# A fused encoder on one Trainium2 core: two PSUM banks of the expert stage emptied by two engines

## What was changed

The sum of a block is put together by three engines. VectorE's `finish(F)` keeps only the first addition (bank `QB[0]` and the residual into `RES`). ScalarE copies bank `QB[1]` into a new buffer `RQ` in SBUF, behind its Relu pair of step `4F+5` (for block 0 behind that of step 7). GpSimd then adds `RQ` to `RES`, in front of its residual addition for block `F+2`. `token_major(F)` waits for that sum and stands one step later in VectorE's list, behind `weigh(4F+6)`. TensorE's first third-layer matmul of a block waits for both, `res` and `res_q`. The last block keeps the two additions of VectorE, the second of them at the start of `token_major`. `RQ` lies in the memory of `LI`, which nothing else uses in this stage.

```diff
+        RQ = [LI[:, 0:512], LI[:, 512:1024]]
...
             for F in range(2 * G):
-                after(pool, b["res"], 2 * F - 3)
+                after(pool, b["res"], F - 1)
                 nc.gpsimd.tensor_tensor(rowsof(R1[F % 2]), rowsof(HH[:, HC * F:HC * F + HC]),
                                         BOW.unsqueeze(1).to_broadcast([P, 2, T]), ALU.add).then_inc(b["res_a"], 1)
+                if F > 0:
+                    pool.wait_ge(b["res"], F)
+                    pool.wait_ge(b["res_q"], F)
+                    nc.gpsimd.tensor_tensor(RES[(F - 1) % 2], RES[(F - 1) % 2], RQ[(F - 1) % 2], ALU.add)\
+                        .then_inc(b["res_sum"], 1)
...
+                F = t // EP - 1
+                if t % EP == 1 or t == N_AHEAD:
+                    act.wait_ge(b["l3_mm"], F + 1)
+                    after(act, b["res_sum"], F - 1)
+                    nc.scalar.activation(RQ[F % 2], QB[1][:, :], ACT.Identity).then_inc(b["res_q"], 1)
...
                 if p == 0:
-                    after(pe, b["res"], 2 * F)
+                    after(pe, b["res"], F)
+                    after(pe, b["res_q"], F)
...
                 nc.vector.tensor_tensor(RES[F % 2], QB[0][:, :], R1[F % 2], ALU.add).then_inc(b["res"], 1)
-                dve.wait_ge(b["res"], 2 * F + 1)
-                nc.vector.tensor_tensor(RES[F % 2], QB[1][:, :], RES[F % 2], ALU.add).then_inc(b["res"], 1)
 
             def token_major(F):
-                dve.wait_ge(b["res"], 2 * F + 2)
+                if F < 2 * G - 1:
+                    dve.wait_ge(b["res_sum"], F + 1)
+                else:
+                    dve.wait_ge(b["res"], F + 1)
+                    nc.vector.tensor_tensor(RES[F % 2], QB[1][:, :], RES[F % 2], ALU.add).then_inc(b["res"], 1)
+                    dve.wait_ge(b["res"], F + 2)
                 after(dve, stored[F % 2], 64 * (F // 2))
...
-                if t == EP + 1:
+                if t == EP + 2:
                     token_major(0)
...
-                if t % EP == 1:
+                if t % EP == 2:
                     token_major(t // EP - 1)
```

More of the change, by code:

```diff
@@ L233, in build @@
             "lg_mm", "mx", "nmx", "ex", "rc", "wn", "wb", "w_mm", "w_out", "wt_mm", "wt_out", "bo_mm", "bo_out",
-            "ws_out", "l1_mm", "h1", "l2_mm", "h2", "hw", "l3_mm", "res_a", "res", "tr_out")}
+            "ws_out", "l1_mm", "h1", "l2_mm", "h2", "hw", "l3_mm", "res_a", "res", "res_q", "res_sum", "tr_out")}
         stored = [sem("b_stored0"), sem("b_stored1")]
```

## The computation

```python
h = tok(x)                                   # 8 rounds of a recurrence over the batch's neighbours
h = h + attn(layernorm(h))                   # a gated linear recurrence with normaliser and rms norm
h = h + ffn(layernorm(h))

def ffn(x):                                  # 8 experts, all of them on every position
    w = softmax(mean(x, axis=0) @ Wr + br)   # one weight for each position and expert
    h = relu(bn(einsum('bfd,edh->bfeh', x, W1) + b1))
    h = relu(bn(einsum('bfeh,ehk->bfek', h, W2) + b2))
    y = einsum('bfeh,ehd->bfed', h, Wo) + bo
    return einsum('bfed,fe->bfd', y, w)
```

## Where the time went without the edit

| What | Value |
|---|---|
| Median of 3 runs | 651.35 us (648.98 to 654.53) |
| Profiled execution | 656.66 us |
| its span from first to last instruction | 654.9 us |
| PE busy | 594.1 us (91%) |
| DVE busy | 438.4 us (67%) |
| ACT busy | 343.4 us (52%) |
| POOL busy | 128.8 us (20%) |
| expert stage's regular part (blocks 1 to 14) | from about 491 us to 641.56 us |
| TensorE's mean granted clock | 0.95 |

### Its profile

How to read it: one execution, slowest core, us unless ns; L and a number is a source line. 1 busy time by engine, 2 the same in 40 slices (tenths; PEclk the granted TensorE clock), 3 DMA queues, 4 the chain that set the end, 5 groups by cost and what they waited for, 6 DMA issues and landing times.

```text
span 654.9 us, 11761 instructions
## 1 busy us (share of the span) xinstructions
PE 594.1 (91%) x4715; PEld 231.9 (35%) x4715; DVE 438.4 (67%) x742; ACT 343.4 (52%) x609; POOL 128.8 (20%) x145
## 2 busy tenths in 40 slices
PE   7889898999999999999999999786479999999995
PEld 5233342344334334334334334342323333333331
DVE  2335864893895895894795794782277767676765
ACT  1237352854845845845845846965213444444441
POOL 9100020132113113113113113242220101010100
PEclk8999996989999999989999989997579999999998
DMA  1300000000000000000000000000002121212122
GB/s 41 87 3 2 1 3 0 1 2 3 2 1 3 2 1 4 0 2 5 1 0 2 1 1 2 0 1 1 6 2 33 17 33 17 35 18 33 17 33 33
DMA packets 37433, 7.29 MB, mean 11 GB/s; under 512 B 36405, under 2 KB 36701, under 8 KB 37373
## 3 DMA queue, kind: packets, MB, share of 16 engines
q1 hardware_dynamic: 36301, 5.72, 5.1%
q0 software_dynamic: 768, 0.69, 0.4%
q10 hardware_dynamic: 304, 0.07, 0.0%
HBM read 2.26 MB, written 4.19 MB: 10 GB/s over the span
## 4 chain that ended last, share of the span: by engine, by line
PE 73%; DVE 18%; issue 4%; ACT 3%; POOL 1%; POOLq 0%; DVEq 0%
PE TB L731 14%; PE TB L721 9%; PE QB L1079 7%; PE QB L754 6%; PE TB L848 6%; PE QB L781 5%; PE TB L856 4%; DVE M L1241 3%; PE QB L774 3%; PE TB L829 3%; PE QB L856 2%; PE TB L781 2%; DVE E L1412 2%; PE QB L798 2%; DVE XC_IS L1422 2%
## 5 line engine op out<-in xcount | busy, mean ns | idle before, releaser
L479 ACT ACTIVATE U<-TB 128x512 f32<-128x512 f32 x128 | 69.5, 596 | 135.1 <-PE TB L721 135.1
L731 PE MATMUL TB<-U,w2T 64*64 64x512 f32 x896 | 130.4, 618 | 8.6 <-ACT U L479 4.7
L694 ACT ACTIVATE E<-TB,bn_t 128x512 f32<-128x512 f32 x114 | 72.1, 683 | 95.5 <-PE TB L848 95.5
L1123 DVE TENSOR_SCALAR U<-TB 128x512 f32<-128x512 f32 x128 | 82.0, 683 | 57.5 <-PE TB L721 57.5
L721 PE MATMUL TB<-X,w_in 6*128 6x512 f32 x512 | 74.0, 648 | 2.1 <-DVE fw L1355 0.9
L848 PE MATMUL TB<-XN,fw 64*64 64x512 f32 x512 | 69.6, 605 | 1.2 <-DVE AT L1394 0.9
L731 PEld LDWEIGHTS TB<-U,w2T 64*64 64x64 f32 x896 | 43.8, 136 | 67.1 <-issue 30.1
L1079 PE MATMUL QB<-E,fwo 64*64 64x512 f32 x240 | 63.2, 598 | 4.1 <-DVE XC_IS L1422 3.5
L1079 PE MATMUL QB<-E,fwo_sw 64*64 64x512 f32 x240 | 62.4, 598 | 0.0
L1412 DVE SCALAR_TENSOR_TENSOR E<-TB,t_neg,AT 128x512 f32<-128x512 f32 x56 | 39.5, 747 | 29.8 <-PE TB L856 29.8
L754 PE MATMUL QB<-XC_IS,wproj 64*64 64x512 f32 x384 | 56.5, 606 | 2.9 <-ACT LI L582 2.7
(11 more groups left out here) (218 smaller groups left out, 918.7 us busy)
## 6 DMA issues: line engine op xcount, KB each, us to landing
result<-V SPq DMA_DIRECT2D x64, 64.0 KB, 1.8
X<-in_x SPq DMA_DIRECT2D x32, 8.0 KB
XN<-in_ffn_v SPq DMA_DIRECT2D x2, 256.0 KB, 4.3
XN<-in_ffn_g SPq DMA_DIRECT2D x2, 256.0 KB, 4.7
fw<-in_ffn_W POOLq DMA_DIRECT2D x2, 128.0 KB, 2.9
fw<-in_ffn_W POOLq DMA_DIRECT2D x2, 64.0 KB, 2.6
fwo<-in_ffn_Wo POOLq DMA_DIRECT2D x2, 64.0 KB, 2.3
fwo_sw<-in_ffn_Wo POOLq DMA_DIRECT2D x2, 64.0 KB, 2.3
```

Source lines behind the costliest of these rows:

```text
L479: nc.scalar.activation(U3[:, 2 * j:2 * j + 2, 1:T + 1], rowsof(TB[j][:, :]), ACT.Relu)\
L694: nc.scalar.activation(H1[t % 2][:, k, :], TB[k][:, :], ACT.Relu, bias=bn_t[:, 0, t % EP:t % EP + 1]).then_inc(b["h1"], 1)
L731: pe.matmul(TB[j][half[r ^ (j % 2)], :], w2T[half[r], D * r:D * r + D], U3[half[r], 2 * j:2 * j + 2, 2 * down:2 * down + T], start=True, s ...
L1123: nc.vector.tensor_scalar(U3[:, 2 * j:2 * j + 2, 1:T + 1], rowsof(TB[j][:, :]), 0.0, None, ALU.max)\
```

## On the chip

The kernel now needs 1.4% less time.

The changed kernel took 643.24 us (642.78 to 644.83), the kernel before 651.89; the ratio is 0.986 with a 95% interval of 0.982 to 0.991. In two later comparisons on other occasions it was 0.990 (0.986 to 0.993) and 0.987 (0.982 to 0.991). The prediction was 0.990 and 644.7 us.

What follows compares the result with a forecast made beforehand. The prediction took the expert stage to be bound by TensorE plus a 0.476 us stall per block. Loop -6.66, first block -0.2 and tail +0.2 sum to -6.66, from 651.35 to 644.7 us; range 642.6 to 648.6.

Steps and rivals of the forecast that it cites:

- The loop: Expert-stage block boundaries: TensorE's stall of 0.476 us for VectorE's second addition goes, 14 times, -6.66 us.
- The first block: Third layer there waits for VectorE; one addition less, but weighing meets two GpSimd additions (2.42): -0.2 us, bounds -0.7 to +1.1.
- The tail: Last block: the transpose of the block before moves in front of the last weighing, so the last third layer waits: +0.2 us.
- TensorE's margin for VectorE's release: Block boundary: third-layer matmuls could start at 554.78, before they are due at 554.92; margin 0.14 us, cost zero.
- rival 1: Block boundary: weight load released late, 1.7 us lost, or first block's low clock lasts longer, 1.0 to 1.5; 646.2 to 648; chance 0.14.
- ScalarE's copy: Block boundary: copy of bank 1 takes 613 ns in ScalarE's idle time, 0.23 us before the next Relu pair is due.
- Rival 2: Block boundary: stall moves to ScalarE; a copy twice as long makes the Relu pair 0.38 late; about 650 us; chance 0.06.
- GpSimd: After each block boundary: its sum takes 1.27 us, ends 3.1 us before the transpose needs it, and is hidden.
- rival 3: Loop: GpSimd's additions hold up VectorE's weighing after each boundary, 1.25 x 14 = 17.5 us slower, to 662; chance 0.04.
- rival 4: Block boundary: TensorE waits on as before, the single addition queueing behind a late weighing; 651 us; chance 0.03.

Runs made afterwards that it cites:

- moved_only: Kernel before with only the transpose moved, behind the second weighing of the next block; VectorE keeps both additions: 651.86 us, ratio to before 1.000.
- sum_on_dve: Changed kernel, but VectorE instead of GpSimd adds ScalarE's copy to the sum, directly before the transpose: 646.40 us, ratio to before 0.991.
- add_late: Changed kernel with an extra half-width VectorE addition into scratch memory, in front of the one that releases bank 0: 648.04 us, ratio to before 0.992.
- again: The changed kernel without an edit, measured once more: 645.61 us, ratio to before 0.990.
- two_after_copy: Changed kernel with two more ScalarE copies, SBUF to scratch memory, right behind the copy that releases the bank: 652.26 us, ratio to before 1.000.
- sum_twice: Changed kernel with a second GpSimd addition of the same size, into scratch memory, in front of each sum: 645.34 us, ratio to before 0.990.
- changed_again: The changed kernel without an edit, measured on another occasion: 644.14 us, ratio to before 0.987.
- both ends edited: Changed kernel, transpose back behind the first weighing, block 0's sum behind step 6's weighing; two runs: 643.97 us (0.987), 644.85 us (0.988).

## Review

### Why the prediction was right

- **The loop, -6.66.** Right: 151.52 - 145.03 = 6.49, and with the tail's 0.19 it is 6.68, 14 blocks of 10.30. `moved_only`, `sum_on_dve` and `add_late` show that it is the release of the bank and nothing else of the change. Of the 0.476 the later start of the third layer is 0.42 (555.34 instead of 554.92); the rest is the first layer behind it, 0.91 instead of 0.86 later, as in `add_late`.
- **The first block, -0.2.** Right in direction and about in size: 10.53 against 10.34, 10.35 and 10.49 at the same mean clock. Counted from step 3 the weighing of step 5 ended at 4.34 (`again`) instead of 4.57, 0.23 earlier, and the pair took 2.41 where 2.42 was expected. The reason given was only half right: not the number of GpSimd's additions decides (2.42 with two, 1.92 with one), but, as far as the starts tell, who is first. In `sum_on_dve` one addition sufficed for 2.42 when VectorE started 0.16 ahead of it; in the kernel before GpSimd started 0.57 ahead, and it was 1.92. And the prediction left out that the weighing of step 6 meets GpSimd too, 2.42 instead of 1.37. That this cost nothing was luck: TensorE's weight load for it came 0.45 later anyway (495.29 in `again`).
- **The tail, +0.2.** Right: 145.03 against 144.84 with the transpose back in its place.
- **TensorE's margin for VectorE's release.** Taken as 0.14, measured as 0.25; zero cost was right. The sign given for rival 1, a weight load held back beyond its normal place, did appear (0.31 ahead of its matmuls instead of 0.43), but without a loss.
- **ScalarE's copy.** Taken as 613 ns with a margin of 0.23; the copy took 0.60 and left 0.24. Rival 2's mechanism is real (`two_after_copy`), but its condition is not: a doubled copy takes 0.49 more and costs 0.02 a block.
- **GpSimd.** The sum took 1.28 and lay in spare time, as said; `sum_twice` rules rival 3 out. With blocks of 10.30 rival 4 is out as well.
- **The time.** 643.24 instead of 644.7. The first comparison gave 8.65 us, of which 6.5 to 6.7 is shown to be the change: 6.49 from step 8 on in every profile, and 6.67 from step 3 on for the two profiles with the same clock. The rest was argued, not shown: step 3 was reached between 479.94 and 488.16 in the profiles, although nothing ahead of it differs in the code, and the three profiles with the old additions reached it at 484.03 to 488.14. What remains differs by occasion: the medians differ from those of before by 0.4 us more than step 8 to the end does for `again`, but by 2.7 for `changed_again`, and in that same comparison by 2.5 for `two_after_copy`, whose expert stage is longer than before. Whether the two kernels differ ahead of the stage by 1 or 2 us on average stays open. The chances put 0.42 on faster by over 1%, and that was rather low: all three comparisons came out on that side (1.4, 1.05 and 1.35%), though each interval still holds 1%.

### What to carry to other kernels

Where an accumulating PSUM bank is the wait, ask which engine is free at the moment of release, not which has less to do over the stage: moving one of two bank reads to an engine idle at that moment gave back the whole wait, and the work put together later could even stay on the old engine. Before giving an idle engine such work, measure the time up to its next due instruction: ScalarE was idle for half of the stage, but had 0.24 us left behind the copy, and another 1.0 us there took all of the gain. Where a run's time varies by more than the effect, compare two marks inside the stage at the same granted clock.

### What was not expected of the hardware

TensorE's granted clock in block 0 took one of three courses, and one and the same kernel took two of them (the kernel before 0.87 and 0.74, both ends edited 1.00 and 0.87): over 13 us a mean of 1.00, 0.87 or 0.74, that is none, 3.4 or 6.8 us at 1.2 GHz instead of 2.4 (for 0.87: (1 - 0.87) x 13 / 0.5). Where it fell, it fell after a stretch in which TensorE waited for VectorE's weighings; in four profiles it stayed at 1.00 through such a stretch. The kernel before took 10.53 us from step 3 to step 8 at 0.87 and 12.19 at 0.74.

ScalarE's instructions overlap at their ends: a 128x512 copy lasts 0.60, but the next one starts 0.49 behind it; so an instruction added there costs less than its duration. And a 128x512 GpSimd addition that reads one operand twice took 1.04 instead of 1.28 (`sum_twice`).
